# Scores and edge masks in four 64x64 tiles of the TensorE array, in an eight-core attention and FFN layer

## The edit

A score tile is made by four matmuls of 64 rows by 64 columns instead of two of 64 by 128: each key head's 128 keys are split in two halves of 64. The mask of an edge tile is also added by four matmuls of 64 by 64, with a 64x64 identity held on both halves of the partitions, instead of two matmuls of the full array. The mask triangle is stored once per 128 queries (512 columns instead of 1024) and is read for the four heads through a stride of zero. The order of the score tiles and their waits stay the same.

```diff
-        tri_sb = sb("tri_sb", [128, 1024], BF16)
-        id_sb = sb("id_sb", [128, 128], BF16)
+        tri_sb = sb("tri_sb", [128, 512], BF16)
+        id_sb = sb("id_sb", [128, 64], BF16)
...
                 for par in range(2):
-                    base = par * 64
-                    mm = tensor.matmul(
-                        out[:, par * 512:(par + 1) * 512],
-                        KT[base:base + 64, p * CTX + ca * 128: p * CTX + ca * 128 + 128],
-                        QT_h[base:base + 64, blk, qt % 4, :, p * 4:(p + 1) * 4, :],
-                        start=True, stop=not edge)
+                    for kh in range(2):
+                        base, k0 = par * 64, p * CTX + ca * 128 + kh * 64
+                        mm = tensor.matmul(
+                            out[kh * 64:kh * 64 + 64, par * 512:(par + 1) * 512],
+                            KT[base:base + 64, k0:k0 + 64],
+                            QT_h[base:base + 64, blk, qt % 4, :, p * 4:(p + 1) * 4, :],
+                            start=True, stop=not edge, tile_position=(base, kh * 64))
                 if edge:
-                    moff = 0 if t == 0 else 512
                     for par in range(2):
-                        mm = tensor.matmul(out[:, par * 512:(par + 1) * 512], id_sb[:, :],
-                                           tri_sb[:, moff:moff + 512], start=False, stop=True)
+                        for kh in range(2):
+                            base, m0 = par * 64, (0 if t == 0 else 256) + kh * 128
+                            mm = tensor.matmul(
+                                out[kh * 64:kh * 64 + 64, par * 512:(par + 1) * 512],
+                                id_sb[base:base + 64, :], tri_sb[base:base + 64, m0:m0 + 128].rearrange("p (a b q) -> p a b q", a=2, b=1).broadcast_to([64, 2, 4, 64]),
+                                start=False, stop=True, tile_position=(base, kh * 64))
                 mm.then_inc(sem["score"], 1)
...
-    trim = np.ascontiguousarray(
-        np.concatenate([np.tile(m[:, a * 64:(a + 1) * 64], (1, 4)) for m in (m0, m8) for a in range(2)],
-                       axis=1)).astype(ml_dtypes.bfloat16)
-    ident = np.eye(128, dtype=ml_dtypes.bfloat16)
+    trim = np.ascontiguousarray(np.tile(np.concatenate(
+        [m[kh * 64:kh * 64 + 64] for m in (m0, m8) for kh in range(2)], axis=1), (2, 1))).astype(ml_dtypes.bfloat16)
+    ident = np.ascontiguousarray(np.tile(np.eye(64, dtype=ml_dtypes.bfloat16), (2, 1)))
```

More of the change, by code:

```diff
@@ L296, in build_nc @@
     b2c = nc.dram_tensor("b2c", [128, DCH], F32, kind="ExternalInput").ap()
-    trimask = nc.dram_tensor("trimask", [128, 1024], BF16, kind="ExternalInput").ap()
-    identin = nc.dram_tensor("identin", [128, 128], BF16, kind="ExternalInput").ap()
+    trimask = nc.dram_tensor("trimask", [128, 512], BF16, kind="ExternalInput").ap()
+    identin = nc.dram_tensor("identin", [128, 64], BF16, kind="ExternalInput").ap()
     validrep = nc.dram_tensor("validrep", [128, CTXCH * 32], BF16, kind="ExternalInput").ap()
```

## The computation

```python
def attn(x):                                   # D = 64, WINDOW = 1024
    scores = einsum('bqhd,bkhd->bhqk', q, k) / sqrt(D)
    scores = 30.0 * tanh(scores / 30.0)
    mask = (j <= i) & (j > i - WINDOW)
    p = softmax(where(mask, scores, -1e30), axis=-1)
    return einsum('bhqk,bkhd->bqhd', p, v).reshape(b, s, 1024) @ Wo.T

def ffn(x):
    h = relu(einsum('bsd,fd->bsf', x, quantize(W1)) + b1)
    return einsum('bsf,df->bsd', h, quantize(W2)) + b2

x = layernorm(x + attn(x))
x = layernorm(x + ffn(x))
```

## The kernel as it stood

| what | value |
|---|---|
| time, median of 3 | 1026.28 us |
| profiled execution, its own time | 1023.05 us |
| span of its slowest core | 1021.5 us (cores 989.5 to 1021.5) |
| mean granted TensorE clock by core | 0.959 to 0.979 |
| TensorE matmul busy | 898.6 us (88%), 5988 instructions |
| ScalarE busy | 624.0 us (61%) |
| VectorE busy | 501.0 us (49%) |
| GpSimd busy | 405.7 us (40%) |
| score matmuls (L727) | 576, mean 393 ns |
| mask matmuls (L735) | 128, mean 393 ns |
| chain that ended last | PE 50%, ACT 15%, DVE 13%, DMA 10% |
| of it at L727 and at L735 | 4% and 2% |

### Profiler output for the unedited kernel

The page is one execution under the profiler, slowest core; times in us unless marked ns, Lnnn a source line. Parts: engine busy times, 40 slices in busy tenths (PEclk is TensorE's granted clock), DMA queues, the critical chain, the costliest instruction groups (busy, mean ns, idle before and its releaser), DMA issues.

```text
span 1021.5 us, 17224 instructions; the slowest of 8 cores (989.5 to 1021.5 us)
## 1 busy us (share of the span) xinstructions
PE 898.6 (88%) x5988; PEld 374.3 (37%) x5988; DVE 501.0 (49%) x635; ACT 624.0 (61%) x489; POOL 405.7 (40%) x385
## 2 busy tenths in 40 slices
PE   4999896978596899987989999989999999999993
PEld 1534342323132333432333333333444444444441
DVE  2177665566884643455483321426524244732125
ACT  0698996968386698996976877677677110021000
POOL 2000016678936599998450160006205204407002
PEclk9999998989798899998989999999999999999997
DMA  9986997988458987785111133311211641224212
GB/s 189 174 225 193 266 183 190 291 250 252 112 161 259 310 219 198 214 235 126 42 42 36 49 126 123 104 42 42 62 52 53 226 124 63 77 68 139 89 42 83
DMA packets 56211, 146.35 MB, mean 143 GB/s; under 512 B 6720, under 2 KB 15040, under 8 KB 54464
## 3 DMA queue, kind: packets, MB, share of 16 engines
q1 hardware_dynamic: 43776, 119.02, 37.9%
q0 software_dynamic: 11776, 25.17, 13.4%
q10 hardware_dynamic: 576, 1.05, 0.3%
HBM read 138.92 MB, written 18.87 MB: 154 GB/s over the span
## 4 chain that ended last, share of the span: by engine, by line
PE 50%; ACT 15%; DVE 13%; DMA 10%; issue 9%; POOL 1%; SPq 1%; DVEq 0%; ACTq 0%; POOLq 0%
PE gps L683 16%; PE gps L669 15%; ACT Pst L833 8%; ACT Tst L815 6%; PE spsP L727 4%; PE gps L637 4%; PE pvO L754 4%; DVE QT L929 3%; DMA qld<-w1P 2%; PE spsP L735 2%; DMA qin<-w1P 2%; DMA wk_bf<-wkP 2%; DMA qin<-w2P 2%; DVE den_sb L859 2%; DMA w1q<-qout 2%
## 5 line engine op out<-in xcount | busy, mean ns | idle before, releaser
L815 ACT ACTIVATE Tst<-spsP 128x1024 f32<-128x1024 f32 x288 | 280.5, 1023 | 104.2 <-PE spsP L727 74.0
L833 ACT ACTIVATE Pst<-Tst,cm 128x3072 bf16<-128x3072 f32 x96 | 274.0, 2854 | 12.6 <-ACT Tst L815 0.9
L669 PE MATMUL gps<-QT,ring 128*128 128x512 bf16 x1024 | 238.9, 389 | 23.1 <-DVE hT L983 11.3
L683 PE MATMUL gps<-hT,ring 128*128 128x512 bf16 x1024 | 228.7, 380 | 6.8 <-DVE hT L983 2.6
L669 PEld LDWEIGHTS gps<-QT,ring 128*128 128x128 fp8e4 x1024 | 97.9, 99 | 155.7 <-issue 50.5
L683 PEld LDWEIGHTS gps<-hT,ring 128*128 128x128 fp8e4 x1024 | 97.0, 98 | 131.6 <-issue 20.0
L727 PE MATMUL spsP<-QT,KT 64*128 64x512 bf16 x576 | 107.8, 393 | 41.9 <-ACT Tst L815 38.0
L983 DVE TENSOR_SCALAR hT<-gps,b_sb 128x512 bf16<-128x512 f32 x77 | 56.9, 748 | 162.7 <-PE gps L669 162.3
L754 PE MATMUL pvO<-Pst,Vv 128*32 128x512 bf16 x1152 | 105.4, 396 | 5.1 <-DVE QT L863 5.1
L798 ACT ACTIVATE hT<-gps,b_sb 128x512 bf16<-128x512 f32 x51 | 34.9, 685 | 120.7 <-PE gps L669 120.7
L481 POOL TENSOR_SCALAR qld<-qld,lim,nlim 128x1024 f32<-128x1024 f32 x64 | 80.5, 1258 | 44.3 <-DMA qld<-w1P 30.6
(11 more groups left out here) (82 smaller groups left out, 728.9 us busy)
## 6 DMA issues: line engine op xcount, KB each, us to landing
qin<-w1P SPq DMA_DIRECT2D x32, 512.0 KB, 6.4
qld<-w1P SPq DMA_DIRECT2D x32, 512.0 KB, 5.5
qin<-w2P SPq DMA_DIRECT2D x32, 512.0 KB, 8.3
ring<-w1q SPq DMA_DIRECT2D x64, 256.0 KB, 2.7
qld<-w2P SPq DMA_DIRECT2D x32, 512.0 KB, 4.8
ring<-w2q SPq DMA_DIRECT2D x64, 256.0 KB, 2.8
ring<-wob SPq DMA_DIRECT2D x32, 256.0 KB, 5.9
xb<-xP POOLq DMA_DIRECT2D x5, 1024.0 KB, 28.1
```

The costliest lines, as they stand in the source:

```text
L669: mm = tensor.matmul(out[:, :], weight(tile, (fc % 2) * 8 + dc), QT_r[:, k, dc, :], start=(dc == 0), stop=(dc == DCH - 1))
L683: mm = tensor.matmul(out[:, :], weight(tile, fc % 16), hT[:, fc * 512:(fc + 1) * 512], start=(fc == 0), stop=(fc == NFC - 1))
L815: scalar.activation(Tst[:, (T % 3) * 1024:(T % 3 + 1) * 1024], spsP[T % 2][:, :], AF.Tanh, scale=1.0 / 240.0).then_inc(sem["tanh"], 1)
L833: scalar.activation(Pst[c % 2][:, :], Tst[:, :], AF.Exp, bias=cm30[:, :], scale=30.0).then_inc(sem["expd"], 1)
```

## Timing with the edit

New time over old: 0.9896, so faster.

The changed kernel takes 1012.69 us (median of 4 runs, 1010.16 to 1015.90). Its ratio to the kernel before, measured beside it, is 0.9896 with a 95% interval of 0.9860 to 0.9932. That is 10.7 us less, worked out on 1026.28 us; the interval reaches from 7.0 to 14.4 us. The two medians lie 13.6 us apart, within that interval; what follows goes by ratios. Runs in which one die ran some per cent longer at a lower granted clock are left out of every time and ratio here.

What follows compares the result with a forecast made beforehand. TensorE was taken to bound the kernel where the change acts; 32 x 0.32 plus 32 x 0.43 gave 24 us saved on edge tiles, six to seven tenths reaching the end, about 15 us, hence 1011 us (1002 to 1022).

Steps and rivals of the forecast that it cites:

- The four quarter products run side by side: On edge tiles, four quarter mask products stream together, so the mask set falls from 0.43 to 0.22 us.
- A change of shape costs about 0.1 us: On TensorE, each change of tile shape costs about 0.1 us; the one between scores and mask goes.
- the rival that it was the wait for the sums just written: Between scores and mask, the 0.1 us comes from accumulating onto scores just written: edge tile 0.86 us; no chance given.
- The other 224 score tiles neither gain nor lose: On non-edge score tiles, sets still take 0.22 us; twice as many weight loads and matmuls hide behind the streams.
- Six to seven tenths of the saving reach the end: Of 24 us of TensorE time saved on edge tiles, about 15 us shorten the kernel.
- The rest is swallowed where TensorE waits for others: In stretches where TensorE waits for quantization, norms or transfers, the saving is lost; no separate size given.

## Review

### Why the prediction was right, and what was off in it

The kernel got faster by 10.7 us (1.04%), to 1012.69 us, where 15 us and 1011 us had been forecast. That 1011 and 1012.69 lie so close is in part luck: the forecast started from 1026.28 us, and the same kernel's medians beside the later runs were 1019.5 to 1021.4 us, while the changed kernel took 1011.4 us when it was run again. The main cause is the edge tiles' time on TensorE: the stretch from an edge tile's scores to the next work fell from 0.86 us to 0.55 us, and to 0.46 us where another score tile follows, on 64 tiles. It has two parts, and each was made by itself. With the mask alone in four 64x64 products, which halves its stream, the edge tile took 0.66 us and the kernel 0.9930 of the time before; with only the change of array shape between scores and mask taken away and the mask as long as ever, the edge tile took 0.75 and 0.66 us and the kernel 0.9972 (0.9935 to 1.0008; the mean of its eight cores fell by 5.6 us, with a standard error of 0.8 us). With the scores alone in quarters there was no gain (1.0005). That the edge tiles set the end, and not something that came along with them, is shown by the dose: with the mask three times the kernel took 1.0102 of the time before, with no mask at all 0.9847.

Point by point:

- **The four quarter products run side by side.** Right. A set of four 64x64 products starts 0.22 us after its like, as two 64x128 products did. The Trainium skill, TensorEngine Tiling (Array Packing), section Key Properties, says that different tiles can load weights and multiply in parallel; the trace agrees: four products start and end as one set every 0.22 us in 64x64 as in 128x32.
- **A change of shape costs about 0.1 us.** Right: sets start 0.32 us apart across a change and 0.22 us without one, and the run with the mask in the scores' own shape excludes the rival that it was the wait for the sums just written. The same section of that page says that changing the tiling mode drains TensorE while changing only the tile doesn't; the trace agrees in the gap of 0.10 us, and doesn't show the drain itself.
- **The other 224 score tiles neither gain nor lose.** This step failed, though by little. The first 64x64 set after another shape takes 0.24 us where a 64x128 set takes 0.22, and 0.34 instead of 0.32 if something else follows. At 128 entries beside the edge tiles' own that is 2.6 us, so the net saving is 20 and not 24 us. The loads of 64x64 weights are also longer (105 ns in the mean, 93 ns for 64x128). The Trainium skill, TensorEngine Tiling (Array Packing), section Gotcha 2: Feature Incompatibilities, says that column tiling excludes the fast weight load. The trace doesn't bear this out as the cause: loads of 128x32, column tiles too, took 97 to 98 ns, no more than the 98 to 100 ns of most full-array loads, and no run shows where the 0.02 us come from.
- **Six to seven tenths of the saving reach the end.** This term was mis-sized: the change gave 10.7 us (7.0 to 14.4) and, measured again, 9.0 us (6.1 to 11.8) of 20, about half, and with the mask products dropped as well it was 15.6 us (11.7 to 19.6) of 34. Of the 4 to 6 us by which the saving fell short of 15 us, 2.5 us come from the step before (20 us instead of 24) and 2 to 3.5 us from this one. Lengthening counts no differently, as far as it is resolved: the mean of the eight cores moved by 0.41 of the TensorE time with the change, by 0.41 without any mask, and by 0.44 of the 27.5 us that the mask three times adds to the change.
- **The rest is swallowed where TensorE waits for others.** Right in kind. Where TensorE alone is the limit most of the saving arrives: four successive attention units (15 to 18 of 32, each from its first score product to that of the next) on core 0 took 18.4, 18.4, 19.8 and 18.4 us before and 17.7, 17.9, 19.4 and 17.9 us after, 2.1 of the 2.5 us that their edge tiles save. Units 24 to 27 and 29 to 32, which last the same on all cores to 0.1 us, took 211.7 us together before and 208.1 us after, 3.6 of 5.0 us. The last of them took 23.6 us before and 23.7 us after, with all of its saving gone.

Two places that give time back can be named. First, the granted clock. TensorE's 2.7 us wait for a tanh near 650 us is in both kernels. Timeline of TensorE and then windows (granted clock third from the right), core 2 of the kernel before:

```profile
667.08 0.39 PE L727 MATMUL spsP<-QT,KT 64*128 64x512 bf16 x2 [2.72 <-ACT Tst L815]
```

```profile
665.00:670.00 5.00, 2.92 (x33) 1.38 (x34) 0.00 (x0) 4.85 (x6) 0.00 (x0) 1.00 0.01 2
670.00:675.00 5.00, 5.00 (x26) 2.02 (x25) 1.60 (x3) 3.69 (x3) 0.00 (x0) 1.00 0.33 105
```

and the same two views of core 5 of the kernel after:

```profile
648.37 0.64 PE L728 MATMUL spsP<-QT,KT 64*64 64x512 bf16 x4 [2.70 <-ACT Tst L819]
```

```profile
640.00:650.00 10.00, 7.30 (x52) 2.77 (x53) 5.13 (x13) 8.00 (x12) 0.00 (x0) 0.91 0.12 29
650.00:655.00 5.00, 5.00 (x36) 2.01 (x32) 1.45 (x3) 3.00 (x2) 0.00 (x0) 0.84 0.09 19
```

Before, the clock stays at 1.00 after the wait on seven of eight cores. After the change it falls to 1.2 GHz on all eight, and the unit around it (28), though its edge tiles are shorter, takes 30.2 to 30.5 us instead of 29.4. The one core that already fell before took 31.1, so a fall costs some 1.7 us here. It doesn't follow the load alone: with the mask three times the clock fell there on all eight cores too, and without any mask on one. Over the runs of each kernel the time at the lower clock, 2 x (1 - mean clock) x span, rises from 66.7 to 69.3 us with the change and to 76.0 us without any mask; at most half of the difference, 1.3 and 4.7 us, is lost (the three means have standard errors of 0.7 to 1.2 us). The Trainium skill, TensorE: Matmul & The Clock Gate, section What's actually happening, says that the low clock is the default and activity releases it; the trace agrees in that the clock falls behind a wait, and shows too that the same wait doesn't always bring it.

Second, a multiply of VectorE near 470 us. With the change it took 9.1 to 10.3 us on five of eight cores in one profiled execution and on six in another, before it 0.8 to 1.3 us on all eight. It then starts within 1.3 us of the start of a run of eight GpSimd subtractions, no longer held back by the wait for TensorE's sums of squares that it had before (2.45 us on one core, where it took 0.76 us), and the attention unit behind it (22) takes 26 to 29 us instead of 21.5. How many cores it hits goes with the saving: five of eight without any mask, three each with the mask alone in quarters and with only the shape change gone, one with the scores alone in quarters, none with the mask three times. Units 21 to 23 together took 67.9 us before, 71.2 us with the change (mean of the cores in two profiled executions) and 66.6 us with the run moved behind the multiply, which then took 0.7 to 1.0 us on all cores. Over the runs the cores' mean gained some 2 us by that move, hardly more than its error of 1.1 us, and the slowest core showed no gain: 0.9927 of the time before, beside 0.9912 for the change as it is. So this wait is real, and that it holds the slowest core isn't shown. Of the 20 us that TensorE saves, what beyond these two places swallows the remainder on the slowest core wasn't taken apart and stays open; the profile only shows it in the stretches where ScalarE is busy 94 of 100 us or the units end at something else.

### What to carry to other kernels

Lay small products that stand between others out in the shape of their neighbours: here the shape alone was worth 0.1 us at each change, as much per boundary as half of a 512-column stream. Price a saving on TensorE by starts of successive sets, which were right to 0.02 us, and then count only about half of it in a kernel whose engines take turns at the limit, as here. After making one engine faster, look at what now meets: a wait that is new on most cores can be found in one trace, but whether it matters must be tried, since the slowest core may not be among those that pay.

### What the runs showed of the hardware that was not expected

- A 128x512 fp32 multiply of VectorE, with both inputs in SBUF, took 10.32 us instead of 0.76 when issued 0.07 us after the start of a run of eight GpSimd tensor operations, and ended only behind that run. Issued 2.3 us into the run it took 0.76 us. The Trainium skill, GPSIMD Engine Reference, section Specifications, says that GpSimd shares its SBUF interfaces with VectorE and contends with its instructions of two SBUF inputs; the trace agrees and adds that VectorE can be kept out for all eight instructions, or for none. The delay alone doesn't decide between the two: on one core VectorE was blocked when issued 1.28 us into the run, on another it took 0.76 us when issued 1.06 us into it. What goes with it is how GpSimd came to the run. In the eight profiled executions in which the run hadn't been moved (64 cores) the multiply took over 9 us on 23 cores, and on all of these GpSimd had been idle for only 0.03 us before its run; on the 41 others it had been idle for 0.47 us or more, but for one, where the run began after the multiply had ended. No run varied this by itself, so that it is the cause isn't shown.
- Reading the mask triangle through a stride of zero for four heads cost nothing: sets with it start 0.22 us apart (704.58 to 705.33 holds three of them and a change of shape), as sets that read plain columns do.
- Less work for TensorE went with a lower granted clock: from a mean of 0.967 over all runs of the kernel before to 0.965 with the change and 0.962 without the mask, and with the mask three times 0.969. Each of these means has a standard error of about 0.0005.
